# A causal attention and FFN block: the rotary partner made by a partition shuffle, one product moved to GpSimd, wider transposes of the maxima

## The chip, the cores and the metric

One NeuronCore of a Trainium2 chip runs the whole kernel. The metric is the device time of one execution in microseconds (us). The other seven cores are not used.

## The reference

A batch of 8 sequences, 512 tokens, 128 channels, goes through attention with 16 heads of 8 dimensions, a residual and a layer norm, then through a linear layer with block-quantised operands (FP6 grid, blocks of 32), a residual and a second layer norm. Cut to what matters for the change:

```python
q_c = einsum(q_lat, Wq_up_c); q_e = einsum(q_lat, Wq_up_e)      # 4 + 4 dimensions a head; k alike

def _apply_rope(x, cos, sin):
    x1 = x[..., 0::2]
    x2 = x[..., 1::2]
    rot = jnp.stack((-x2, x1), axis=-1).reshape(x.shape)         # the partner of each dimension
    return x * cos[None, None] + rot * sin[None, None]

q = jnp.concatenate([q_c, _apply_rope(q_e, cos, sin)], axis=-1)
k = jnp.concatenate([k_c, _apply_rope(k_e, cos, sin)], axis=-1)
scores = jnp.where(causal, q @ k.T * scale, -inf)
y = softmax(scores) @ v
x = layernorm(x + y @ Wc)
x = layernorm(x + ffn(x))                                        # quantised operands
```

## The kernel before

**Layout.** Down and up projection are fused once at the start into one 128x128 matrix for each kind (`w_cer`: C plain, E the half that is to be rotated, R the same half with the two dimensions of each pair exchanged). The partition of such a projection is (query or key, dimension, head), with the head innermost, 16 heads: the partner of a dimension lies 16 partitions away, inside one group of 32. The rotation is E * cos + R * sin (the sign is in the sine table). The result is split into three bf16 parts, whose rows go to DRAM and come back stacked, 72 rows, as `q_stack` and `k_stack`; the matmuls of the scores run on these in bf16.

**Scores twice.** For each group of 4 heads TensorE first computes query-major scores into `sq_ps` (lines 575 and 579), of which VectorE takes the negative row maxima (`neg_max`, line 897); GpSimd splits them into three bf16 parts (`max_parts`, lines 1160 to 1201), TensorE transposes these (the use "mT" of the bank `misc`, line 525), ScalarE copies them out (`maxT`, line 739), and a DMA places them as three more rows under `q_stack`. Then TensorE computes key-major scores, maximum already subtracted, into `sk_ps` (line 600), ScalarE takes the exponential (line 795), GpSimd clears the part above the diagonal (lines 1210 to 1225) and TensorE weighs the values (line 625).

**Order.** A batch is a step `b` of 4 groups `g` (4 heads each) of 11 slots `s`. Every engine runs the same loops and has its work written at fixed places (g, s) in its own program; semaphores join them. While step b attends over batch b, its first groups also finish batches b-1 and b-2 (output transposes, projection, layer norms, linear layer), and its projections prepare batch b+2, so they stand only in steps 0 to 5 of 8; batches 0 and 1 are prepared ahead of the loop. Within slot s, ScalarE, VectorE and GpSimd run the listed extras ahead of that slot's exponential or maximum. On TensorE the uses of `misc` come after the slot's key-major scores and values, and ahead of the query-major scores in even slots.

**One bank for everything small.** The PSUM bank `misc` is used in the order of `misc_uses(b)`: each use waits until the one before has been taken. projE stands at (0, 7), "oT" at (0, 10), "yT" at (1, 1), "attn" at (1, 5), projC at (1, 7), projR at (2, 1), and "mT" at slot 3 of every group.

**Places that the change touches.** Before: VectorE multiplies projE by the cosine at (0, 8) out of PSUM; ScalarE copies projR to `r_sb` at (2, 2); GpSimd does `e_sin` at (2, 4), `e_rot` at (2, 6), `e_rest` at (2, 9); ScalarE rounds `e_rot` to the first part at (2, 8). The second and third parts follow at (0, 0) and (0, 2) of the next step. ScalarE's slots 0 to 3 of group 2 also hold four normalisations `x1` (line 758), whose end VectorE awaits for the block maxima `amax` (line 959) at (2, 4).

Of the kernel before, what the change touches and what calls it, by code (L numbers as in the profile page):

```python
# [22 lines left out]
BF16 = mybir.dt.bfloat16  # L23
# [5 lines left out]
P = 128  # L29
# [5 lines left out]
HG = 4  # L35
# [24 lines left out]

def misc_uses(b):

    uses = [(0, 1, "xqT"), (0, 3, "mT"), (0, 5, "ffn"),
            (0, 7, "projE"), (0, 10, "oT"),
            (1, 1, "yT"), (1, 3, "mT"), (1, 5, "attn"), (1, 7, "projC"),
            (2, 1, "projR"), (2, 3, "mT"),
            (2, 10, "oT"), (3, 3, "mT"), (3, 6, "v")]
    if b == NB - 1:
        uses += [(3, 6, "xqT"), (3, 9, "ffn")]
    if b == NB:  # L70
        uses = [use for use in uses if use[2] not in ("xqT", "ffn")]
    return uses
# [35 lines left out]
def use_count(what, b, g):  # L108

    n = GROUPS * b + g  # L110
    return {"projC": b + 3, "projE": b + 3, "projR": b + 3, "v": b + 2,
            "yT": b, "attn": b, "xqT": b - 1 + (g == 3), "ffn": b - 1 + (g == 3), "mT": n + 2, "oT": 2 * b + g // 2}[what]


def use_happens(what, b, g):
    n = GROUPS * b + g
    if what == "mT":
        return is_group(n + 1)
    if what == "oT":
        return is_group(n - 1)  # L120
    if what in ("projC", "projE", "projR"):
        return is_later(b + 2)
    if what == "v":
        return is_next(b + 1)
    return is_inner(b - (2 if what in ("xqT", "ffn") and g < 3 else 1))
# [36 lines left out]
def build(nc, x, xT_dram, downT, up, wc, ffn_w, ffn_b, rotary, out):  # L162
    with ExitStack() as ctx:
        def sb(name, shape, dt=F32):
            return ctx.enter_context(nc.sbuf_tensor(name, shape, dt))
# [17 lines left out]
        r_sb = sb("r_sb", [P, T])  # L183
# [5 lines left out]
        max_parts = [sb(f"max_parts{i}", [P, PARTS * HG * TB], BF16) for i in range(2)]  # L189
# [61 lines left out]
        mT_ps = misc[0:PARTS * HG * TB, 0:P // 2].bitcast(BF16)  # L251
# [22 lines left out]
        c_parts_ready = sem("c_parts_ready")  # L274
        e_sin_ready = sem("e_sin_ready")
# [185 lines left out]
        def _(pe):  # L461
# [46 lines left out]
            def use_misc(i, b, par):  # L508
# [5 lines left out]
                if what in ("projC", "projE", "projR"):  # L514
                    kind = ("projC", "projE", "projR").index(what)
# [170 lines left out]
        def _(act):  # L686
# [32 lines left out]
            def step(b, par):  # L719
                for g in range(GROUPS):  # L720
                    n = GROUPS * b + g
                    for s in range(SLOTS):
                        if (g, s) == (2, 2) and is_later(b + 2):
                            act.wait_ge(bank_ready["projR"], b + 3)
                            reached(act, e_sin_ready, b)
                            nc.scalar.activation(r_sb[:], misc[:], ACT.Copy).then_inc(bank_taken["projR"], 1)
# [9 lines left out]
                        if (g, s - 1, "mT") in misc_uses(b) and is_group(n + 1):  # L736
                            act.wait_ge(bank_ready["mT"], n + 2)
                            reached(act, max_rows_placed, 16 * n)
                            nc.scalar.activation(maxT[(g + 1) % 2][:, :], mT_ps, ACT.Copy) \  # L739
                              .then_inc(bank_taken["mT"], 1)  # L740
# [21 lines left out]
                        if is_later(b + 2):  # L762

                            cnt = b + 3
                            if (g, s) == (1, 10):
                                act.wait_ge(bank_taken["projC"], cnt)
                                nc.scalar.activation(c_parts[par][:, 1, :], c_rest[:], ACT.Copy) \
                                  .then_inc(c_mid_ready, 1)
                            if (g, s) == (2, 8):
                                act.wait_ge(e_rot_ready, cnt)  # L770
                                reached(act, e_written, 16 * ROW_WRITES * (b + 1))
                                nc.scalar.activation(e_parts[par][:, 0, :], e_rot[:], ACT.Copy) \
                                  .then_inc(e_hi_ready, 1)
# [34 lines left out]
        def _(dve):  # L808
# [107 lines left out]
            def step(b, par):  # L916
                for g in range(GROUPS):
                    n = GROUPS * b + g
                    for s in range(SLOTS):
# [20 lines left out]
                        if (g, s) == (0, 8) and is_later(b + 2):  # L940
                            dve.wait_ge(bank_ready["projE"], b + 3)
                            reached(dve, e_rot_ready, b + 2)
                            nc.vector.tensor_tensor(e_cos[:], misc[:], cos_sb, ALU.mult) \
                              .then_inc(bank_taken["projE"], 1)
# [182 lines left out]
        def _(pool):  # L1127
# [11 lines left out]
            pool.memset(neg_half[:], -0.5)  # L1139

# [39 lines left out]
            def step(b, par):  # L1180
                for g in range(GROUPS):
                    n = GROUPS * b + g
                    for s in range(SLOTS):
                        if s == 0 and is_group(n + 1):
# [16 lines left out]
                            nc.gpsimd.tensor_tensor(mp[:, 2 * w:], max_rest[:], mp[:, w:2 * w], ALU.subtract) \  # L1201
# [46 lines left out]
                        if is_later(b + 2):  # L1248
# [6 lines left out]
                            if (g, s) == (2, 4):  # L1255
                                pool.wait_ge(bank_taken["projR"], cnt)
                                reached(pool, e_rot_ready, cnt - 1)
                                nc.gpsimd.tensor_tensor(e_sin[:], r_sb[:], sin_sb, ALU.mult) \
                                  .then_inc(e_sin_ready, 1)
                            if (g, s) == (2, 6):  # L1260
                                pool.wait_ge(e_sin_ready, cnt - 2)
                                pool.wait_ge(bank_taken["projE"], cnt)
# [3 lines left out]
                            if (g, s) == (2, 9):  # L1266
# [96 lines left out]
```

## Time and profile before

| what | value |
|---|---|
| three runs, us | 411.11, 411.3, 415.7 (median 411.3) |
| profiled execution: its own time, us | 412.58 |
| its span from first to last instruction, us | 411.1 |
| TensorE busy | 362.3 us, 88% |
| VectorE busy | 315.7 us, 77% |
| ScalarE busy | 250.5 us, 61% |
| GpSimd busy | 209.9 us, 51% |
| mean granted TensorE clock | 0.936 of full speed |

The engine times are sums over the span; the execution's own time is 1.5 us more than the span. The chain of waits follows the work that ended last back to the start; a piece that stands in it is one on whose end the end of the execution depended, with everything else as it was.

### The profile page before, as it was taken

What the parts mean: (1) busy time and instruction counts of PE and PEld (TensorE: products, weight loads), DVE (VectorE), ACT (ScalarE), POOL (GpSimd) and SP (SyncE); (2) the same over time, 40 slices, a digit from 0 to 9 for tenths busy, and PEclk for the clock granted to TensorE, in tenths of its full rate; (3) what the DMA queues carried; (4) which work ended last, traced back from release to release, by engine and by line L of the source; (5) the groups of instructions that cost most, each with busy time, mean ns of one, the idle gap of its engine ahead of it and who ended that gap; (6) DMA issues with size and microseconds to landing.
All of it is one profiled execution on the core that took longest, in us unless ns stands there. A gap on an engine that the chain in (4) does not pass through costs nothing.

```text
span 411.1 us, 8103 instructions
## 1 busy us (share of the span) xinstructions
PE 362.3 (88%) x2829; PEld 189.3 (46%) x2869; DVE 315.7 (77%) x541; ACT 250.5 (61%) x497; POOL 209.9 (51%) x394
## 2 busy tenths in 40 slices
PE   8815997999999999999999999999999999987642
PEld 5412443455544554455455544554455444542422
DVE  3665774667799878978897889788978798859485
ACT  1220174766786678667867786677777676768400
POOL 9700133534385648564856467645855435445313
PEclk9865598999999999999999999999999999999956
DMA  8278347513751365336532654267405710001000
GB/s 237 57 174 192 105 93 182 117 53 87 177 126 54 79 169 125 85 78 148 118 85 83 168 118 104 54 158 149 108 28 138 171 31 27 3 4 53 2 26 26
DMA packets 31704, 40.99 MB, mean 100 GB/s; under 512 B 4128, under 2 KB 28064, under 8 KB 29504
## 3 DMA queue, kind: packets, MB, share of 16 engines
q1 hardware_dynamic: 30832, 39.69, 40.2%
q10 hardware_dynamic: 832, 0.79, 0.8%
q8 instruction: 23, 0.38, 0.4%
q14 instruction: 17, 0.14, 0.1%
HBM read 25.40 MB, written 14.68 MB: 97 GB/s over the span
## 4 chain that ended last, share of the span: by engine, by line
PE 50%; DVE 29%; DMA 6%; issue 6%; ACT 5%; POOL 2%; ACTq 1%; SPq 0%; POOLq 0%; DVEq 0%
DVE neg_max L897 13%; PE o_ps L625 12%; PE sq_ps L575 12%; PE sk_ps L600 9%; PE sq_ps L579 4%; PE misc L517 4%; DMA q_stack<-maxT 3%; PE misc L549 2%; ACT x L758 2%; DMA k_rows<-e_parts 2%; ACT probs L795 1%; DVE r_even L1001 1%; PE misc L540 1%; DMA q_stack<-q_rows 1%; DVE amax L959 1%
## 5 line engine op out<-in xcount | busy, mean ns | idle before, releaser
L897 DVE TENSOR_REDUCE neg_max<-sq_ps 128x2 f32<-128x1024 f32 (+2 forms) x192 | 195.2, 1038 | 57.8 <-PE sq_ps L579 56.6
L795 ACT ACTIVATE probs<-sk_ps 128x512 f32<-128x512 f32 x320 | 183.2, 595 | 66.2 <-PE sk_ps L600 62.1
L575 PE MATMUL sq_ps<-k_stack,q_stack 72*128 72x512 bf16 (+3 forms) x512 | 119.1, 313 | 10.5 <-DVE neg_max L897 6.1
L600 PE MATMUL sk_ps<-q_stack,k_stack 128*128 128x128 bf16 (+3 forms) x494 | 109.4, 299 | 9.2 <-ACT probs L795 5.5
L1210 POOL TENSOR_SCALAR_AFFINE_SELECT probs<-probs 128x512 f32<-128x512 f32 x64 | 45.3, 708 | 111.3 <-ACT probs L795 111.3
L625 PE MATMUL o_ps<-probs,v_aug 128*32 128x512 f32 (+3 forms) x1024 | 89.3, 445 | 1.3 <-POOL probs L1210 0.2
L575 PEld LDWEIGHTS sq_ps<-k_stack,q_stack 72*128 72x128 bf16 x512 | 46.9, 100 | 74.0 <-issue 29.4
L579 PE MATMUL sq_ps<-neg_mask,ident_bf 128*128 128x128 bf16 (+2 forms) x330 | 80.2, 243 | 0.0
L600 PEld LDWEIGHTS sk_ps<-q_stack,k_stack 128*128 128x128 bf16 x512 | 42.4, 97 | 49.6 <-ACT probs L795 18.8
L579 PEld LDWEIGHTS sq_ps<-neg_mask,ident_bf 128*128 128x128 bf16 x352 | 35.6, 101 | 5.6 <-issue 0.3
L625 PEld LDWEIGHTS o_ps<-probs,v_aug 128*32 128x32 f32 x1024 | 22.4, 108 | 26.3 <-issue 20.5
L1160 POOL TENSOR_SCALAR max_parts<-neg_max 128x16 bf16<-128x16 f32 x32 | 6.6, 205 | 53.4 <-DVE neg_max L897 53.4
L739 ACT ACTIVATE maxT<-misc 48x128 bf16<-48x128 bf16 x32 | 8.6, 267 | 22.8 <-PE misc L525 22.8
L1219 POOL TENSOR_SCALAR_AFFINE_SELECT probs<-probs 128x512 f32<-128x512 f32 x32 | 20.5, 640 | 0.7 <-ACT probs L795 0.7
L1223 POOL TENSOR_SCALAR_AFFINE_SELECT probs<-probs 128x512 f32<-128x512 f32 x32 | 20.7, 648 | 0.0
L517 PE MATMUL misc<-xT,w_cer 128*128 128x512 f32 x36 | 19.4, 620 | 0.0
L747 ACT ACTIVATE out_sb<-r,shift,rstd 128x128 f32<-128x128 f32 x28 | 13.4, 488 | 8.0 <-POOL shift L1177 8.0
L758 ACT ACTIVATE x<-r,shift,rstd 128x128 f32<-128x128 f32 x28 | 13.6, 486 | 4.5 <-POOL shift L1177 4.5
L1167 POOL TENSOR_TENSOR rstd<-var_eps,neg_half 128x4 f32<-128x4 f32 x14 | 14.2, 1017 | 1.2
L820 DVE BATCH_NORM_STATS2 stats<-r 128x6 f32<-128x128 f32 x56 | 12.2, 281 | 0.5
L789 ACT ACTIVATE o_sb<-o_ps 128x512 f32<-128x512 f32 x16 | 9.6, 597 | 4.9 <-PE o_ps L625 4.2
L525 PEld LDWEIGHTS misc<-ident_bf,max_parts 128*48 128x48 bf16 x32 | 3.2, 99 | 19.6 <-issue 19.6
(158 smaller groups left out, 404.5 us busy)
## 6 DMA issues: line engine op xcount, KB each, us to landing
k_stack<-k_rows SPq DMA_DIRECT2D x15, 576.0 KB
q_stack<-q_rows SPq DMA_DIRECT2D x45, 192.0 KB
k_rows<-c_parts SPq DMA_DIRECT2D x24, 192.0 KB, 3.3
k_rows<-e_parts SPq DMA_DIRECT2D x21, 192.0 KB, 3.2
xT<-in_xT_dram SPq DMA_DIRECT2D x8, 256.0 KB, 2.7
x_res<-in_x_dram SPq DMA_DIRECT2D x8, 256.0 KB, 3.0
out_dram<-out_sb SPq DMA_DIRECT2D x7, 256.0 KB, 3.7
probs<-in_downT_dram SPq DMA_DIRECT2D x3, 512.0 KB, 5.9
```

Source lines behind the costliest of these rows:

```text
L517: mm = pe.matmul(misc[:], w_cer[:, kind, :], xT[par][:], start=True, stop=True)
L575: pe.matmul(bank[:, i * width:(i + 1) * width], q[0:STACK, h, qb * P:(qb + 1) * P], k[0:STACK, h, 0:width], start=(i == 0), stop=False, sk ...
L579: mm = pe.matmul(diag, ident_bf[:], neg_mask[:, 0:nh, :], start=False, stop=True, skip_group_check=True)
L600: mm = pe.matmul(ps_t[:, col:col + T - kb * P], k[:, h, kb * P:(kb + 1) * P], q[:, h, kb * P:T], start=True, stop=True, skip_group_check=True)
L625: mm = pe.matmul(o_ps[VW * j:VW * (j + 1), q0:q1], v_aug[par][:, kb, HG * g + j, :], p_t, start=(s == 0 and g % 2 == 0), stop=(s == 6 and ...
L758: ins = nc.scalar.activation(x1[:, t, :], r1[:, t, :], ACT.Identity, bias=shift[0][:, t:t + 1], scale=rstd[0][:, t:t + 1])
L795: nc.scalar.activation(probs[g % 2][:, s // 2, half:half + T], sk_ps[s % 2][:], ACT.Exp, scale=SCALE).then_inc(exp_ready, 1)
L897: nc.vector.tensor_reduce(dst, src, AX.X, ALU.max, negate=True).then_inc(sq_taken, 1)
L1167: nc.gpsimd.tensor_tensor(rstd[i][:], var_eps[i][:], neg_half[:], ALU.pow) \
L1210: nc.gpsimd.affine_select(out=d, in_=d, compare_op=ALU.is_ge, fill=0.0, base=0, pattern=[[0, 2], [0, 2], [1, P]], channel_multiplier=-1) \
L1219: nc.gpsimd.affine_select(out=d, in_=d, compare_op=ALU.is_ge, fill=0.0, base=0, pattern=[[0, HG], [1, P]], channel_multiplier=-1) \
L1223: nc.gpsimd.affine_select(out=d, in_=d, compare_op=ALU.is_ge, fill=0.0, base=0, pattern=[[0, HG], [1, P]], channel_multiplier=-1) \
```

## The change

Inside the loop the projection R is no longer made. ScalarE copies projE out of PSUM to `e_sb` at (0, 8). VectorE makes the partner at (0, 9) with `stream_shuffle`, which exchanges partition r with r ^ 16 inside each group of 32. GpSimd multiplies `e_sb` by the cosine at (0, 10), `e_swap` by the sine at (1, 2), and adds at (1, 5). ScalarE's first part moves from (2, 8) to (2, 4) and GpSimd's `e_rest` from (2, 9) to (2, 6). The two batches that are prepared ahead of the loop keep their three projections. Besides, `max_parts` is 128 columns wide with zeros behind column 48 (two memsets at the start), so that the "mT" transpose is 128x128; ScalarE still reads the first 48 rows of it.

```diff
+PAIR_SWAP = [row ^ H for row in range(2 * H)]
...
-            (2, 1, "projR"), (2, 3, "mT"),
+            (2, 3, "mT"),
...
-        r_sb = sb("r_sb", [P, T])
+        e_sb = sb("e_sb", [P, T])
+        e_swap = sb("e_swap", [P, T])
...
-        max_parts = [sb(f"max_parts{i}", [P, PARTS * HG * TB], BF16) for i in range(2)]
+        max_parts = [sb(f"max_parts{i}", [P, P], BF16) for i in range(2)]
...
-        mT_ps = misc[0:PARTS * HG * TB, 0:P // 2].bitcast(BF16)
+        mT_ps = misc[:, 0:P // 2].bitcast(BF16)
...
-                        if (g, s) == (2, 2) and is_later(b + 2):
-                            act.wait_ge(bank_ready["projR"], b + 3)
-                            reached(act, e_sin_ready, b)
-                            nc.scalar.activation(r_sb[:], misc[:], ACT.Copy).then_inc(bank_taken["projR"], 1)
+                        if (g, s) == (0, 8) and is_later(b + 2):
+                            act.wait_ge(bank_ready["projE"], b + 3)
+                            reached(act, e_cos_ready, b)
+                            reached(act, e_swapped, b)
+                            nc.scalar.activation(e_sb[:], misc[:], ACT.Copy).then_inc(bank_taken["projE"], 1)
...
-                            nc.scalar.activation(maxT[(g + 1) % 2][:, :], mT_ps, ACT.Copy) \
+                            nc.scalar.activation(maxT[(g + 1) % 2][:, :], mT_ps[0:PARTS * HG * TB, :], ACT.Copy) \
...
-                            if (g, s) == (2, 8):
+                            if (g, s) == (2, 4):
                                 act.wait_ge(e_rot_ready, cnt)
...
-                        if (g, s) == (0, 8) and is_later(b + 2):
-                            dve.wait_ge(bank_ready["projE"], b + 3)
-                            reached(dve, e_rot_ready, b + 2)
-                            nc.vector.tensor_tensor(e_cos[:], misc[:], cos_sb, ALU.mult) \
-                              .then_inc(bank_taken["projE"], 1)
+                        if (g, s) == (0, 9) and is_later(b + 2):
+                            dve.wait_ge(bank_taken["projE"], b + 3)
+                            reached(dve, e_sin_ready, b)
+                            nc.vector.stream_shuffle(e_swap[:], e_sb[:], PAIR_SWAP).then_inc(e_swapped, 1)
...
+            for i in range(2):
+                pool.memset(max_parts[i][:], 0.0)
...
-                            if (g, s) == (2, 4):
-                                pool.wait_ge(bank_taken["projR"], cnt)
+                            if (g, s) == (0, 10):
+                                pool.wait_ge(bank_taken["projE"], cnt)
                                 reached(pool, e_rot_ready, cnt - 1)
-                                nc.gpsimd.tensor_tensor(e_sin[:], r_sb[:], sin_sb, ALU.mult) \
+                                nc.gpsimd.tensor_tensor(e_cos[:], e_sb[:], cos_sb, ALU.mult) \
+                                  .then_inc(e_cos_ready, 1)
+                            if (g, s) == (1, 2):
+                                pool.wait_ge(e_swapped, cnt - 2)
+                                nc.gpsimd.tensor_tensor(e_sin[:], e_swap[:], sin_sb, ALU.mult) \
                                   .then_inc(e_sin_ready, 1)
-                            if (g, s) == (2, 6):
+                            if (g, s) == (1, 5):
+                                pool.wait_ge(e_cos_ready, cnt - 2)
                                 pool.wait_ge(e_sin_ready, cnt - 2)
-                                pool.wait_ge(bank_taken["projE"], cnt)
                                 reached(pool, e_parts_ready, cnt - 1)
                                 nc.gpsimd.tensor_tensor(e_rot[:], e_cos[:], e_sin[:], ALU.add) \
                                   .then_inc(e_rot_ready, 1)
-                            if (g, s) == (2, 9):
+                            if (g, s) == (2, 6):
                                 pool.wait_ge(e_hi_ready, cnt)
```

## Rows read from the trace of the kernel before

**Rows 1.** The page's first part, for TensorE: busy time, share of the span, instructions.

```profile
PE 362.3 (88%) x2829; PEld 189.3 (46%) x2869; DVE 315.7 (77%) x541; ACT 250.5 (61%) x497; POOL 209.9 (51%) x394
```

**Rows 2.** Chain of waits, step b=3: start us, us, piece.

```profile
183.30 0.91 PE misc L517 x2
...
194.39 0.93 PE misc L517 x2
...
198.82 0.93 PE misc L517 x2
...
201.65 0.70 DVE amax L959
...
204.89 1.14 DVE neg_max L897
```

**Rows 3.** The same chain: TensorE around the transposes of step b=3.

```profile
186.00 0.22 PE sk_ps L600
...
188.09 0.45 PE misc L534 x4
...
190.20 0.17 PE misc L525
190.36 0.32 PE sk_ps L600
```

**Rows 4.** Chain of waits over the whole span, longest pieces only.

```profile
61.63 6.99 DMA q_stack<-maxT
...
72.50 0.91 PE misc L517 x2
...
217.89 0.99 PE o_ps L625 x8
...
260.65 0.99 PE o_ps L625 x8
...
303.41 0.99 PE o_ps L625 x8
...
345.03 0.99 PE o_ps L625 x8
```

**Rows 5.** Chain of waits in step b=6, which has no projections.

```profile
325.78 0.02 ACT x L758
...
328.90 0.70 DVE amax L959
```

**Rows 6.** ScalarE's timeline, step b=3: start us, us, line, operation [idle before <-releaser].

```profile
197.70 0.49 ACT L758 ACTIVATE x<-r,shift,rstd 128x128 f32<-128x128 f32 x1 [0.27 <-POOL shift L1177]
...
199.77 0.60 ACT L726 ACTIVATE r_sb<-misc 128x512 f32<-128x512 f32 x1 [0.23 <-PE misc L517]
...
201.13 0.49 ACT L758 ACTIVATE x<-r,shift,rstd 128x128 f32<-128x128 f32 x1
...
202.14 1.74 ACT L795 ACTIVATE probs<-sk_ps 128x512 f32<-128x512 f32 x3
...
206.05 0.63 ACT L772 ACTIVATE e_parts<-e_rot 128x512 bf16<-128x512 f32 x1 [0.58 <-POOL e_rot L1264]
```

**Rows 7.** TensorE in the timeline of step b=3, slot 7 of group 2.

```profile
204.40 0.22 PE L579 MATMUL sq_ps<-neg_mask,ident_bf 128*128 128x128 bf16 x1
```

**Rows 8.** VectorE's timeline, step b=3.

```profile
184.61 0.68 DVE L943 TENSOR_TENSOR e_cos<-misc,rotary_sb 128x512 f32<-128x512 f32 x1
...
187.05 0.49 DVE L911 TENSOR_TENSOR y<-misc,inv_sum 128x128 f32<-128x128 f32 x2
```

**Rows 9.** GpSimd's timeline, step b=3.

```profile
186.98 0.21 POOL L1160 TENSOR_SCALAR max_parts<-neg_max 128x16 bf16<-128x16 f32 x1 [0.39 <-DVE neg_max L897]
...
187.97 0.22 POOL L1201 TENSOR_TENSOR max_parts<-max_rest,max_parts 128x16 bf16<-128x16 f32 x1
```

**Rows 10.** Groups by line and shape, GpSimd: busy us, mean ns.

```profile
L1264 POOL TENSOR_TENSOR e_rot<-e_cos,e_sin 128x512 f32<-128x512 f32 x6 | 10.2, 1701 | 0.5
...
L1258 POOL TENSOR_TENSOR e_sin<-r_sb,rotary_sb 128x512 f32<-128x512 f32 x6 | 7.6, 1274 | 0.0
```

More of the change, by code:

```diff
@@ L110, in use_count @@
     n = GROUPS * b + g
-    return {"projC": b + 3, "projE": b + 3, "projR": b + 3, "v": b + 2,
+    return {"projC": b + 3, "projE": b + 3, "v": b + 2,
             "yT": b, "attn": b, "xqT": b - 1 + (g == 3), "ffn": b - 1 + (g == 3), "mT": n + 2, "oT": 2 * b + g // 2}[what]
@@ L120, in use_happens @@
         return is_group(n - 1)
-    if what in ("projC", "projE", "projR"):
+    if what in ("projC", "projE"):
         return is_later(b + 2)
@@ L274, in build @@
         c_parts_ready = sem("c_parts_ready")
+        e_swapped = sem("e_swapped")
+        e_cos_ready = sem("e_cos_ready")
         e_sin_ready = sem("e_sin_ready")
@@ L513, in use_misc @@
                     pe.wait_ge(bank_taken[before[0]], before[1])
-                if what in ("projC", "projE", "projR"):
-                    kind = ("projC", "projE", "projR").index(what)
+                if what in ("projC", "projE"):
+                    kind = ("projC", "projE").index(what)
                     pe.wait_ge(xT_loaded, 16 * (b + 3))
@@ L1200, in step @@
                             pool.wait_ge(max_mid_ready, m + 1)
-                            nc.gpsimd.tensor_tensor(mp[:, 2 * w:], max_rest[:], mp[:, w:2 * w], ALU.subtract) \
+                            nc.gpsimd.tensor_tensor(mp[:, 2 * w:3 * w], max_rest[:], mp[:, w:2 * w], ALU.subtract) \
                               .then_inc(max_parts_ready, 1)
```

## The prediction

> **What bounds the kernel now.** I read the page's busy shares first: TensorE is busy 88% of the span, VectorE 77% [rows 1]. Both shares are averages over stretches with different limits, so the chain of waits has to say which stretch belongs to whom. In a middle step such as b=3 it has two halves. From the start of group 0 to slot 1 of group 2 it runs along TensorE without a hole, and all three projections stand in it, 0.91 to 0.93 us each [rows 2]. Behind projR it goes over ScalarE (the copy `r_sb` and the last normalisations of x1 [rows 6]), at 201.65 to VectorE's `amax`, and stays on VectorE up to the next step, whose first long TensorE piece starts at 217.89 [rows 2, 4]. So a step is 42.8 us (217.89 to 260.65) [rows 4]: about 25 us of TensorE, 2 of ScalarE, 15 of VectorE. What falls away on TensorE in the first half counts in full; in the second it counts only if it lets `amax` start earlier and VectorE stays fed.
>
> Step 6 is a free experiment, since it makes no projection at all: it takes 41.6 us (303.41 to 345.03) [rows 4], only 1.1 less, though three pieces of 0.92 are gone. There other waits come last. It serves below as a bound.
>
> **projR in step 0.** In step 0 no x1 and no `amax` exist yet. The chain shows a wait for the rows of the maxima (a DMA, 61.63, 6.99 us) and then TensorE again with projR at 72.50 [rows 4], which lies behind that wait. Nothing new stands in its place: 0.93 saved, nothing if ScalarE's exponentials come last there (bound: 0 to 0.93).
>
> **projR in steps 1 to 5.** Before, x1's four normalisations start at 197.70, released by GpSimd, and the last starts at 201.13. Between them lie `r_sb`, 0.60, and ScalarE's wait of 0.23 for projR [rows 6]. Both go: 0.83. The start of x1 does not move, it hangs on the first half. So `amax` would start at 200.82. Step 6 agrees: 3.12 us from the first x1 piece to `amax` (325.78 to 328.90) [rows 5] against 3.95 in step 3 [rows 2, 6]. The same 0.83.
>
> Does VectorE's half follow? Its length after `amax` is 16.24 us in step 3 [rows 2, 4] and 16.13 in step 6 [rows 4, 5], where GpSimd has no `e_sin`, `e_rot`, `e_rest` and ScalarE no first part. So the most that the emptier GpSimd can give there is 0.11, and the most for a step is 0.94. But the change puts ScalarE's first part, 0.63 [rows 6], at (2, 4), ahead of that slot's exponential, where ScalarE has no hole. That exponential started at 202.14 [rows 6]; it now starts at 202.14 - 0.83 + 0.63 = 201.94, only 0.20 earlier. Queued behind it: TensorE's key scores of slot 6 (they need its bank), the values of slot 6, and the query scores of slots 6 and 7, whose maximum VectorE takes next. TensorE finished these at 204.62 [rows 7], VectorE took them at 204.89 [rows 2]: 0.27 of slack. VectorE can therefore be 0.20 + 0.27 = 0.47 earlier there, and behind it the first part is gone from (2, 8), so ScalarE is no longer last. With the 0.11 I take 0.6 a step, between ends of 0.20 and 0.94: 5 x 0.6 = 3.0. `e_rest` comes to (2, 6), beside VectorE's product `t_q`. There `e_rot` stood before, and took 1.70 where `e_sin`, a product of the same size, took 1.27 [rows 10]: the two engines hinder each other by some 0.4. Before it was GpSimd that waited; if it is now VectorE, 0.4 of the 0.6 goes, which is the lower end.
> The Trainium skill (GPSIMD Engine Reference, Specifications) has both engines share their way to SBUF when a VectorE instruction has two SBUF inputs. If that alone decided, the sum would come to rival 1's time.
>
> **The wide transposes.** In step 3 the 48-column transpose takes 0.17 of the chain and the next key-scores matmul, 512 columns, 0.32; the same matmul behind a 128x128 transpose takes 0.22 [rows 3]. So 0.10 goes where TensorE turns from the 48-column form to the full one; that it does the same turning into 128x128 from the values' form of 32 columns stays. At 128 columns the 0.32 should read 0.22. The transpose moves the same 128 columns, so I add nothing for it (bounds -0.1 to +0.1 each). On TensorE's stretches of the chain I count 16 such transposes: four in steps 0 and 1 beside those that end in the DMA wait, two in each of the six steps 2 to 7. 16 x 0.10 = 1.6. In VectorE's halves it is worth nothing.
>
> The Trainium skill (TensorEngine Tiling (Array Packing), Key Properties) says that a change of tiling mode drains TensorE. By it two changes around each transpose become one, and the term is the same 1.6; it speaks against whoever reads both the 0.17 and the 0.32 as the price of the narrow form and expects 3.2.
>
> **The handoffs in group 0.** projE's piece ends at 184.21 [rows 2]. ScalarE's copy takes 0.60 as `r_sb` does [rows 6], so the shuffle starts near 184.88 where the cosine product started at 184.61 [rows 8]: 0.27 later. No row shows a shuffle. The nearest is that product, 0.68 for the same 512 columns [rows 8]; I take it. Queued behind the shuffle on VectorE are two maxima, the reciprocals and `y`, which ended at 187.54 [rows 8]; TensorE's transposes of `y` stand in the chain at 188.09 [rows 3]. The slack is 0.55, less the time of the signal, so 0.27 costs 0 to 0.1 a step: 0.2 in all. Were the shuffle free, nothing would be gained, since `y` isn't last. The price from above is in the rivals.
> The Trainium skill (VectorE: DVE Perf Modes, The perf-mode tier table) gives a shuffle one element a cycle, some 2400 ns for 2048; a quarter of that is an estimate of 0.6, with which the sum would be the same.
>
> ScalarE's copy also delays the last two exponentials of group 0 by about 0.3. "oT" fills TensorE there, and the next key scores come at 186.00 [rows 3], so this is hidden; without "oT" (step 0) it is nearly exposed.
>
> GpSimd gets `e_cos`, 1.27 as the sine product [rows 10], ahead of the maxima's split. It was free 0.39 before 186.98, so the split starts near 187.9 instead, and ends near 189.15 instead of 188.19 [rows 9]. TensorE transposes at 190.20 [rows 3]: 1.0 of slack, no cost. `e_sin` and `e_rot` stand ahead of diagonal clearings that are awaited a group later. No DMA moves: the third part is still made at (0, 2), and SyncE's order is the same. The two memsets lie in the start, 0 to 0.3; I take 0.1.
>
> **Sum.** 0.93 + 3.0 + 1.6 - 0.2 - 0.1 = 5.2 us from the execution's own 412.6: 407.4. That execution is 1.3 above the median 411.3, so 406.1.
>
> **Rivals.**
> 1. ScalarE's first part, or `e_rest` in `t_q`'s way, takes it back: only 0.20 of each step survives, 0.93 + 1.0 + 1.6 - 0.3 = 3.2, so 408.1. For it: ScalarE has no hole from 197.70 to the exponentials of slots 4 to 6 [rows 6]. Against: the 0.27 of slack.
> 2. VectorE's half moves whole: 0.93 + 4.7 + 1.6 = 7.2, so 404.1. For it: step 6.
> 3. The wide transposes save nothing, the hole comes from something else: 3.6, so 407.7.
> 4. Slower: the shuffle handles its four groups of 32 partitions one after another, 4 x 0.68 = 2.7. Then `y` comes 2.3 late, TensorE waits some 1.8 at (1, 1) in five steps, 9.0, against 5.2 saved: 3.8 slower, 415.1. It decides from about 2.0 us a shuffle. Against: no 128-partition operation of VectorE here costs by the quarter.
> 5. The change doesn't do what it says for the time: projR only stood in the chain because the wait behind it (GpSimd's shift, or the x1 data) would have come last anyway, and TensorE's freed time turns into idle time: 411.3.
>
> **Chances.** Forecast (404.9 to 407.3) 0.52; rival 1 0.16; rival 2 0.13; rival 3 0.09; rival 4 0.05; rival 5 0.05. The range goes from just under rival 2 to just under rival 5, 403.4 to 410.8; it leaves out rivals 4 and 5 and the tails. Two per cent is 8.2 us, about what a measurement of this kernel can tell from no change. Faster by over that, 0.07, needs more than every term at its best; slower by over that, 0.04, needs a shuffle above 3.5 us; within it 0.89.
>
> **What would show it.** TensorE's line 517 group has 12 records fewer. `amax` starts about 3.1 us behind the first x1 piece in steps 1 to 5 (step 3.95 before). The shuffle has about 0.7. The matmul behind a maxima's transpose reads 0.22 in the chain. The exponential of slot 4 of group 2 stands behind the first part, and the maximum of slot 7 waits for TensorE. A step is about 42.0 us instead of 42.8, and step 6 about 41.4. The forecast is wrong if `y`'s transposes or the x1 pieces wait longer, or if the rows of the maxima arrive later in groups 1 and 2.

## The result, and the profile after

| | this kernel, median (range), us | kernel before, median (range), us | ratio, 95% interval |
|---|---|---|---|
| after | 410.61 (408.12 to 414.8, 20 runs) | 412.32 (410.11 to 417.33, 20 runs) | 0.9942 (0.9914 to 0.9971) |

That is 2.4 us faster by the ratio, where the prediction's sum was 5.2. The ratio compares the executions that were not marked slow (over 1.5% above the fastest of their kernel: one of after, two of before), so it is not that of the medians, whose difference is 1.7. The single executions spread over some 7 us in either kernel, more than the change is worth. The median, 410.61, still lies inside the forecast range, 0.2 below its slow end. The profiled execution took 409.24, its span 407.7 (before: 412.58 and 411.1). On the whole page almost nothing moves, TensorE excepted, which loses 5 us of work [rows 1]:

```profile
PE 357.1 (88%) x2817; PEld 186.1 (46%) x2857; DVE 316.3 (78%) x547; ACT 248.3 (61%) x497; POOL 212.7 (52%) x402
```

Twelve TensorE records have gone and the share of busy time is still 88%: the page can't say where the gain went. The chain of waits can. Its large pieces over the whole span, as in [rows 4]:

```profile
62.91 7.20 DMA q_stack<-maxT
...
174.77 0.99 PE o_ps L631 x8
...
216.99 1.00 PE o_ps L631 x8
...
259.23 1.00 PE o_ps L631 x8
...
301.46 0.99 PE o_ps L631 x8
...
342.85 1.00 PE o_ps L631 x8
```

A middle step is 216.99 to 259.23, 42.2 us, where it was 42.8; step 6 is 41.4 where it was 41.6. Inside step b=3 the same chain, to be laid beside [rows 2, 3]:

```profile
182.83 0.91 PE misc L523 x2
...
185.72 1.00 PE o_ps L631 x8
...
187.59 0.56 PE misc L540 x4
...
189.81 0.16 PE misc L531
189.97 0.22 PE sk_ps L606
...
200.68 0.27 ACT maxT L746
200.95 0.52 ACT e_parts L779
201.47 0.49 ACT probs L802
202.00 0.39 PE sk_ps L606
202.39 0.79 PE o_ps L631 x16
...
203.87 1.23 DVE neg_max L904
205.10 0.68 DVE pow L978
```

Three things are to be seen. The key scores behind the wide transpose read 0.22, before 0.32. The transposes of `y` read 0.56 for four, before 0.45. And behind the last `x1`, ScalarE's first part `e_parts` stands in the chain, then that slot's exponential, then TensorE's key scores, values and query scores, and only then VectorE's maximum of slot 7: a new stretch over three engines. VectorE's timeline of the same stretch, with the line of the shuffle (start, us, operation, in brackets the idle time before it and who ended it):

```profile
184.41 0.01 DVE L950 LOAD_MASK_SELECT e_swap<-e_sb  x1 [0.19 <-ACT e_sb L733]
184.41 0.74 DVE L950 STREAM_SHUFFLE e_swap<-e_sb 128x512 f32<-128x512 f32 x1
...
186.88 0.49 DVE L918 TENSOR_TENSOR y<-misc,inv_sum 128x128 f32<-128x128 f32 x2
...
200.34 0.69 DVE L965 TENSOR_REDUCE amax<-x 128x16 f32<-128x512 f32 x1
...
202.68 0.95 DVE L974 TENSOR_TENSOR t_q<-x,mx_inv 128x512 f32<-128x512 f32 x1
203.87 1.23 DVE L904 TENSOR_REDUCE neg_max<-sq_ps 128x2 f32<-128x1024 f32 x1 [0.24 <-PE sq_ps L585]
```

The shuffle of 512 columns takes 0.74. The maximum of slot 7 waits 0.24 for TensorE, so that `t_q`, VectorE's product for the quantisation, which takes 0.95 beside GpSimd's `e_rest`, isn't what is last.

I cut each step at four places: the first value matmul of group 0, the first x1 piece, the start of `amax`, the start of slot 7's maximum. Mean over steps 2 to 5, from the starts in the first trace of each, in us:

| kernel | step | group 0 to x1 | x1 to amax | amax to slot 7 | slot 7 to next step |
|---|---|---|---|---|---|
| before | 42.76 | 22.64 | 3.94 | 3.16 | 13.02 |
| after | 42.23 | 22.52 | 3.12 | 3.53 | 13.05 |

The second part is the projection and its copy gone (0.82), the third is 0.37 given back, the fourth doesn't move.

### The profile page after: what moved, and what is told of

The parts are those of the page before. It is cut to its first block, busy times and chain, and to the rows that moved or that the text cites. A ratio compares the mean times of both kernels' runs of the same rounds, so it can differ in the third digit from the quotient of the medians.

```text
span 407.7 us, 8086 instructions
## 1 busy us (share of the span) xinstructions
PE 357.1 (88%) x2817; PEld 186.1 (46%) x2857; DVE 316.3 (78%) x547; ACT 248.3 (61%) x497; POOL 212.7 (52%) x402
## 4 chain that ended last, share of the span: by engine, by line
PE 49%; DVE 25%; ACT 9%; issue 6%; POOL 5%; DMA 4%; ACTq 1%; POOLq 0%; SPq 0%; DVEq 0%
PE sq_ps L581 12%; PE o_ps L631 12%; DVE neg_max L904 12%; PE sk_ps L606 9%; ACT probs L802 4%; PE sq_ps L585 4%; ACT x L765 2%; DMA q_stack<-maxT 2%; POOL rstd L1175 2%; PE misc L546 2%; PE misc L555 2%; DMA k_rows<-e_parts 1%; DVE r_even L1007 1%; PE misc L523 1%; PE misc L535 1%
## 5 line engine op out<-in xcount | busy, mean ns | idle before, releaser
L581 PE MATMUL sq_ps<-k_stack,q_stack 72*128 72x512 bf16 (+3 forms) x512 | 120.4, 316 | 10.4 <-DVE neg_max L904 7.7
L1218 POOL TENSOR_SCALAR_AFFINE_SELECT probs<-probs 128x512 f32<-128x512 f32 x64 | 44.1, 689 | 97.4 <-ACT probs L802 97.4
L631 PE MATMUL o_ps<-probs,v_aug 128*32 128x512 f32 (+3 forms) x1024 | 88.4, 442 | 1.3 <-POOL probs L1218 0.2
L746 ACT ACTIVATE maxT<-misc 48x128 bf16<-48x128 bf16 x32 | 8.6, 268 | 21.2 <-PE misc L531 21.2
L1227 POOL TENSOR_SCALAR_AFFINE_SELECT probs<-probs 128x512 f32<-128x512 f32 x32 | 20.5, 640 | 0.7 <-ACT probs L802 0.7
L1231 POOL TENSOR_SCALAR_AFFINE_SELECT probs<-probs 128x512 f32<-128x512 f32 x32 | 20.7, 648 | 0.0
L523 PE MATMUL misc<-xT,w_cer 128*128 128x512 f32 x24 | 12.9, 620 | 0.0
L531 PEld LDWEIGHTS misc<-ident_bf,max_parts 128*128 128x128 bf16 x32 | 3.1, 98 | 19.6 <-issue 19.6
```

Source lines behind the costliest of these rows:

```text
L523: mm = pe.matmul(misc[:], w_cer[:, kind, :], xT[par][:], start=True, stop=True)
L581: pe.matmul(bank[:, i * width:(i + 1) * width], q[0:STACK, h, qb * P:(qb + 1) * P], k[0:STACK, h, 0:width], start=(i == 0), stop=False, sk ...
L631: mm = pe.matmul(o_ps[VW * j:VW * (j + 1), q0:q1], v_aug[par][:, kb, HG * g + j, :], p_t, start=(s == 0 and g % 2 == 0), stop=(s == 6 and ...
L1218: nc.gpsimd.affine_select(out=d, in_=d, compare_op=ALU.is_ge, fill=0.0, base=0, pattern=[[0, 2], [0, 2], [1, P]], channel_multiplier=-1) \
L1227: nc.gpsimd.affine_select(out=d, in_=d, compare_op=ALU.is_ge, fill=0.0, base=0, pattern=[[0, HG], [1, P]], channel_multiplier=-1) \
L1231: nc.gpsimd.affine_select(out=d, in_=d, compare_op=ALU.is_ge, fill=0.0, base=0, pattern=[[0, HG], [1, P]], channel_multiplier=-1) \
```

## The experiments

Each set ran on one chip and shared its runs of the kernel before. The diffs are against the kernel after, unless said otherwise.

**Again, for the size.** The kernel after ran unchanged in three more sets, the kernel before against itself in two timed ones and once for a profile alone.

> The changed kernel once more, as a measure for the others and for what differs between two profiles of one program. Theory A (the steady steps give 0.54 us each, and the first 1.2 us that the changed kernel's profile lost before step 0's projE is chance of the clock): the ratio to the kernel before is 0.992 to 0.996, and the place of step 0's projE (54.8 before, 56.0 after) moves by 0.5 us or more against the first profile. Theory B (something of the change makes the start longer): projE stands at 56.0 again, within 0.2.

> The kernel before once more, for a second profile. Theory A: TensorE's clock rises for good in the start at another moment than in the first profile (51.6 us) and the first weighing of values stands later than 57.2, at 58 to 60, as in all five profiles of changed kernels; then the 1.2 us that the first two profiles differ by there is chance. Theory B: 57.2 again, and the start is slower by the change. Middle steps 42.76 in either.

> The changed kernel a third time. In the traces the loop is 3.7 us shorter than before (ratio 0.991), but the timed runs gave 0.9942 and 0.9958. Theory A (spread of the runs, in which the start and the clock's falls move): 0.990 to 0.996, and over the three sets a mean near 0.993. Theory D (something real of 1 to 2 us outside the loop): 0.994 to 0.997 once more.

> The kernel before timed against itself: what this comparison gives for no change. Ratio 0.997 to 1.003; steps 42.76 and 41.62 in the trace; start of the first query scores anywhere from 32.7 to 36.6.

> The changed kernel a fourth time. Its loop is 3.6 us shorter in every trace (0.9913), three sets of timed runs gave 0.9942, 0.9958 and 0.995. Theory A (chance of start, late rows of the maxima and clock): this set lies at 0.990 to 0.994. Theory D (1 to 2 us are really lost outside the steady steps): 0.994 to 0.997.

> The kernel before against itself again: 0.997 to 1.003. Its trace is the fourth for where the start, step 0 and the steps with late rows of the maxima lie: if theory D is right and it is the start, the first value weighing stands before 58 here and behind it in d1.

| | this, us | before, us | ratio, 95% |
|---|---|---|---|
| after, second set | 411.24 | 413.6 | 0.9958 (0.9921 to 0.9995) |
| after, third set | 411.8 | 413.74 | 0.995 (0.9916 to 0.9983) |
| after, fourth set | 410.82 | 413.91 | 0.9946 (0.9915 to 0.9978) |
| before, profile only | 411.43 (one run) | | |
| before, third set | 414.06 | 413.74 | 1.0019 (0.9982 to 1.0057) |
| before, fourth set | 413.03 | 413.91 | 0.9974 (0.9943 to 1.0004) |

Four sets of after agree on 0.9942 to 0.9958, some 2.1 us. The first was no accident. The third and fourth lie where the expectations put a real loss outside the steady steps (0.994 to 0.997), the fourth above what they gave to chance alone (0.990 to 0.994). Since four profiles of each kernel exist, the stretches can be averaged:

| stretch (mean of four traces), us | before | after | difference | forecast |
|---|---|---|---|---|
| start, to the first values of group 1 of step 0 | 58.33 | 58.97 | +0.64 | +0.1 |
| the rest of step 0 | 32.13 | 32.40 | +0.27 | -1.13 |
| step 1 | 42.01 | 41.48 | -0.53 | -0.76 |
| steps 2 to 5 | 171.34 | 169.18 | -2.16 | -3.04 |
| steps 6 and 7 | 80.88 | 80.43 | -0.45 | -0.40 |
| tail | 26.72 | 26.72 | 0.00 | 0 |
| span | 411.40 | 409.15 | -2.25 | -5.23 |

The loop from step 1 on gains 3.1 of the forecast 4.2; step 0 gains nothing on average; the start is 0.6 longer. The first two traces of each kernel had this so evenly (58.47 and 58.51 for 57.19 and 57.21) that it looked like the change's. The third and fourth of before then gave 60.22 and 58.70, and the fourth of after 57.97. And 0.45 of the 0.64 is already there where VectorE ends `c_parts` of batch 0 (on average at 19.64, before at 19.20); what the chain runs over up to that point is the same in both kernels. So most of it is chance; the experiment on the memsets asks about the rest.

**The transposes alone, and the change without them.** The diff is that of the narrow kernel; wide only is the opposite edit, made in the kernel before.

```diff
-        max_parts = [sb(f"max_parts{i}", [P, P], BF16) for i in range(2)]
+        max_parts = [sb(f"max_parts{i}", [P, PARTS * HG * TB], BF16) for i in range(2)]
...
-        mT_ps = misc[:, 0:P // 2].bitcast(BF16)
+        mT_ps = misc[0:PARTS * HG * TB, 0:P // 2].bitcast(BF16)
...
-            for i in range(2):
-                pool.memset(max_parts[i][:], 0.0)
```

> The change with the maxima's transposes left at 48 columns, without the two memsets. By the term of the prediction (0.10 for each of 16 transposes on TensorE's stretches) the key scores behind them read 0.32 again, a middle step takes 0.2 more than with the full change (42.4 against 42.2), and the execution 1.6 us more, ratio to before 0.996 to 1.000. Rival (the hole isn't due to the form): no difference to the full change beyond 0.5 us.

> The kernel before with only the 128-column transposes and their two memsets. By the same term: 0.22 behind the transpose, middle steps 42.56 instead of 42.76, step 6 41.4 instead of 41.6, the whole 1.6 us less, ratio 0.996. If the two memsets cost in the start (theory B), the first query scores come 0.2 to 0.4 later and the ratio is 0.997 or above.

Narrow: 412.2, ratio 0.9955 (0.9925 to 0.9985), a little below the 0.996 to 1.000 that was expected. Wide only: 413.38, 1.001 (0.9985 to 1.0034), where 0.996 was. By the steps both show the term where it was put. The chain of the narrow kernel, step 3:

```profile
192.89 0.17 PE misc L531
193.05 0.32 PE sk_ps L606
```

The 0.32 is back. Its steps 2 to 4 are 42.47 against 42.23 of after, step 6 is 41.63 against 41.40; wide only has 42.55 and 41.41 where before has 42.76 and 41.62. So it is 0.2 a step of two transposes, as forecast. The timed runs don't show it: six steps of 0.2 should give wide only a ratio of 0.997, which its interval leaves out. Its trace has the span of the first of before, 411.1: the six steps are 1.3 us shorter, and the start is 1.57 longer (58.76 for 57.19), by the spread described above. Whether the same hides the gain in the timed runs is open.

**The first part back at its old place**, and GpSimd's `e_rest` with it.

```diff
-                            if (g, s) == (2, 4):
+                            if (g, s) == (2, 8):
...
-                            if (g, s) == (2, 6):
+                            if (g, s) == (2, 9):
```

> The change with ScalarE's first part back at (2, 8) and GpSimd's e_rest back at (2, 9); shuffle, products and sum stay where the change has them. Theory C (ScalarE's first part ahead of slot 4's exponential and e_rest beside t_q hold the second half back): slot 4's exponential is 0.5 earlier against x1, t_q reads 0.68 instead of 0.95, VectorE's maximum of slot 7 doesn't wait for TensorE, and a middle step takes 41.8 to 42.0 instead of 42.2, the whole 1.0 to 2.0 less than the full change. Rival: what is saved there is given back at slots 8 and 9, where the first part again delays the last exponentials and e_rest meets VectorE's powers; step 42.1 to 42.3.

412.03, ratio 0.9959 (0.992 to 0.9998); steps 42.57 (one with late rows of the maxima, 43.32, left out), worse than after. The stretch from `amax` to slot 7 falls from 3.53 to 3.02 as it should, but the stretch behind it grows from 13.05 to 13.89. VectorE, then GpSimd, in that trace, step 3:

```profile
206.58 0.68 DVE L974 TENSOR_TENSOR t_q<-x,mx_inv 128x512 f32<-128x512 f32 x1
207.25 1.23 DVE L904 TENSOR_REDUCE neg_max<-sq_ps 128x2 f32<-128x1024 f32 x1
...
209.18 1.27 DVE L982 TENSOR_SCALAR pow<-pow 128x512 f32<-128x512 f32 x1
```

```profile
208.83 1.33 POOL L1281 TENSOR_TENSOR e_rest<-e_rot,e_parts 128x512 f32<-128x512 f32 x1
```

`t_q` is back at 0.68 and the maximum no longer waits. Now it is the second `pow`, 0.43 in the kernel after, that takes 1.27: it ends only after `e_rest` (210.16). So the two moved pieces do hold slot 7 back where they are, and the old places are worse, because `e_rest` falls on a VectorE operation there too. The rival had the place right; the time is above what either expected (41.8 to 42.0, or 42.1 to 42.3). No run moves the first part alone. By the trace of after its share before slot 7 would be the 0.24 for which the maximum waits; the other 0.27 of the 0.51 would stay with `t_q`, which `e_rest` lengthens.

**Both away from `amax`.** ScalarE has holes in group 1. The shuffle goes behind `y`, the first part and `e_rest` to (1, 7), the memsets behind the other constants.

```diff
-                        if (g, s) == (0, 9) and is_later(b + 2):
+                        if (g, s) == (1, 2) and is_later(b + 2):
...
-                            if (g, s) == (2, 4):
+                            if (g, s) == (1, 7):
...
-                            if (g, s) == (2, 6):
+                            if (g, s) == (1, 7):
...
-            for i in range(2):
-                pool.memset(max_parts[i][:], 0.0)
...
+            for i in range(2):
+                pool.memset(max_parts[i][:], 0.0).then_inc(zeros_set, 1)
+            pool.wait_ge(zeros_set, 9)
```

> The change with four moves: the shuffle at (1, 2) where VectorE waits for TensorE, ScalarE's first part and GpSimd's e_rest at (1, 7) where both wait, the memsets behind all that the start waits for. Theory C: neither y, nor slot 4's exponential, nor t_q, nor a power is delayed. From x1's start to VectorE's maximum of slot 7 6.1 us instead of 6.65 (7.2 before), transposes of y 0.45 instead of 0.56, a middle step 41.5 to 41.8 instead of 42.2 (42.76 before), the whole 2.5 to 3.5 less than the full change, ratio to before 0.985 to 0.991. Rival: GpSimd's e_rest at (1, 7) delays the clearing of slot 8 and with it the norm's scale, and so x1's start by up to 1.2; step 42.2 or more.

> The change with shuffle, first part, e_rest and memsets moved off, a second set: its steps 2 to 5 are 41.63 against 42.76 and 42.23. Ratio to before 0.984 to 0.990, and 2.0 to 3.5 us below d1.

406.77, ratio 0.988 (0.9833 to 0.9928), and in another set 408.15, 0.9862 (0.9811 to 0.9913): the fastest version here, some 5.3 us under before. Steps 41.63, as expected (41.5 to 41.8). ScalarE and GpSimd, step 3, and below them VectorE where the wait was:

```profile
189.81 0.63 ACT L779 ACTIVATE e_parts<-e_rot 128x512 bf16<-128x512 f32 x1
190.81 0.60 ACT L802 ACTIVATE probs<-sk_ps 128x512 f32<-128x512 f32 x1 [0.37 <-PE sk_ps L606]
```

```profile
190.52 1.16 POOL L1282 TENSOR_TENSOR e_rest<-e_rot,e_parts 128x512 f32<-128x512 f32 x1 [0.74 <-ACT e_parts L779]
```

```profile
199.57 0.67 DVE L974 TENSOR_TENSOR t_q<-x,mx_inv 128x512 f32<-128x512 f32 x1
200.28 1.23 DVE L904 TENSOR_REDUCE neg_max<-sq_ps 128x2 f32<-128x1024 f32 x1
```

The first part lies ahead of a wait of ScalarE, `e_rest` beside no VectorE product, and slot 7's maximum waits for nobody. The step's parts are 22.46, 3.12, 3.01 and 13.04: this is the 0.5 that after gives back in each step. The four moves were made together; only the shuffle and the memsets were also tried alone.

**The shuffle alone.** Only its place, (1, 2) for (0, 9).

> The full change with only the shuffle moved from (0, 9) to (1, 2). If it is the shuffle that delays y: transposes of y read 0.45 in the chain instead of 0.56, and a middle step is 42.1 instead of 42.2. Rival: the maximum of slot 3 comes 0.7 later and TensorE waits for it at slot 6: step 42.2 or more.

> The change with only the shuffle at (1, 2), now timed. By its trace 0.11 in each of five steps: 0.5 us below d1, which the spread of the runs may hide; ratio 0.988 to 0.996.

One run of 407.0, then timed 409.83, ratio 0.9895 (0.9851 to 0.9939). Steps 42.13, 0.10 less than after, all of it ahead of x1 (22.41 for 22.52), and the transposes of `y` again read:

```profile
185.60 0.44 PE misc L540 x4
```

So the shuffle at (0, 9) cost 0.11 a step, just over the 0 to 0.1 that the prediction gave for it. The timed ratio promises more than 0.10 a step (0.6 in all); its interval reaches to that of after.

**The memsets.** The last five lines of the edit above, alone.

> The full change with only the two memsets behind all that the start waits for. Theory B (they cost in the start): first query scores 0.2 to 0.5 earlier against the last of the start's other memsets, whole 0.3 to 1.0 less than the full change. Theory A: nothing beyond the spread of the runs, ratio 0.993 to 0.997; steps 42.2 in either.

> The change with the memsets behind all that the start waits for, again. Before: 0.9922 where the full change had 0.9942 and 0.9958. Theory B (the memsets cost in the start): again 0.5 us or more below c1. Theory A: the difference to c1 has either sign, since in every trace so far the start's projections, not GpSimd's memsets, ended last.

408.75, ratio 0.9922 (0.989 to 0.9953), then 413.4, 0.9972 (0.9929 to 1.0015). The first looked like a find. The second, on another chip, took it back; their mean, 0.9947, is that of after. The traces had said so: with the memsets early GpSimd's last one ends at 18.26, without them at 17.98, and what ScalarE's queue waits for there is VectorE's `c_parts` and `e_parts` of batch 0, of which the first alone ends anywhere from 18.2 to 21.3 in the traces of both kernels. The start up to group 1 averages 58.8 in eight traces with the memsets early, 58.5 in the four where they stand behind the constants, within kernels that each spread over 3 us. The 0.6 of the table above isn't shown to be the change's.

**projR alone, in the kernel before.** The projection and its copy leave, GpSimd's `e_sin` reads `e_cos` in place of `r_sb`. This kernel leaves out the partners of batches 2 to 7, so it measures the term and replaces nothing.

```diff
-            (2, 1, "projR"), (2, 3, "mT"),
+            (2, 3, "mT"),
...
-                        if (g, s) == (2, 2) and is_later(b + 2):
-                            act.wait_ge(bank_ready["projR"], b + 3)
-                            reached(act, e_sin_ready, b)
-                            nc.scalar.activation(r_sb[:], misc[:], ACT.Copy).then_inc(bank_taken["projR"], 1)
...
-                                pool.wait_ge(bank_taken["projR"], cnt)
-                                nc.gpsimd.tensor_tensor(e_sin[:], r_sb[:], sin_sb, ALU.mult) \
+                                pool.wait_ge(bank_taken["projE"], cnt)
...
+                                nc.gpsimd.tensor_tensor(e_sin[:], e_cos[:], sin_sb, ALU.mult) \
```

> The kernel before without projR in the loop and without its copy; the sine product reads the cosine product in its place, so the partners of batches 2 to 7 are wrong data. Nothing else is moved, and the transposes stay at 48 columns. It gives the projR term alone, without shuffle, without ScalarE's first part at (2, 4), with GpSimd's work at its old places. By the prediction's own bounds a middle step is 0.83 to 0.94 shorter: 41.8 to 41.95 instead of 42.76. Rival: GpSimd's sum and e_rest, at (2, 6) and (2, 9), meet VectorE's powers as with the first part back at (2, 8), and part is lost: 42.1 to 42.4. Step 0: 0.9 less than 33.3 by the prediction, 0.3 by what the change gave.

410.32, ratio 0.9903 (0.9865 to 0.9942): 4.0 us. Steps 42.14 (one with late rows of the maxima, 42.89, left out), parts 22.64, 3.12, 3.36, 13.02. That is 0.62 a step. The full change without its wide transposes has 0.29 (42.47 for 42.76): what was moved to make the partner in another way costs half of what the projection gave, 0.11 ahead of x1, 0.17 between `amax` and slot 7, 0.04 behind it. The 0.82 appears in full, and 0.20 of it is given back before slot 7. VectorE and GpSimd, step 2:

```profile
158.71 1.07 DVE L964 TENSOR_TENSOR t_q<-x,mx_inv 128x512 f32<-128x512 f32 x1
159.71 1.21 DVE L893 TENSOR_REDUCE neg_max<-sq_ps 128x2 f32<-128x1024 f32 x1
```

```profile
157.96 1.28 POOL L1254 TENSOR_TENSOR e_sin<-e_cos,rotary_sb 128x512 f32<-128x512 f32 x1
```

`e_sin` began before `t_q` and ended at 159.24; `t_q` waits inside itself, 1.07 for 0.68. No first part is at (2, 4) here, so a GpSimd product that starts before `t_q` costs by itself; in rival 1 it was `e_rest`. The step came out where the rival expectation had it (42.1 to 42.4), and the place was another: `t_q`, while the second `pow` takes 0.74 as in before.

## Why the prediction was wrong in size

**projR in steps 1 to 5, as a saving on ScalarE: right.** 0.83 forecast, 0.82 measured in after, wide transposes or not, and in the kernel without projR alone. (The "15 of VectorE" in a step is 16.2 by the prediction's own rows; nothing hangs on it.)

**What is late next: right place, one term wrong.** The prediction had the exponential of slot 4 behind the first part and VectorE 0.47 earlier at slot 7; it is 0.45 (0.82 less 0.37). That the maximum of slot 7 would wait for TensorE is in the trace. The step "With the 0.11 I take 0.6 a step" failed: the 0.11 was read off step 6, where GpSimd has none of this work; behind slot 7 nothing was gained (13.02 before, 13.05 after). The 0.6 is 0.42, over five steps 0.9 of the missing 3 (5.23 less 2.25 in the table of stretches). The upper end, 0.94, was a real one: the kernel with both moved off gets 0.95 (0.82 and 0.15, less 0.02 behind slot 7).

**projR in step 0: the larger miss.** The step "Nothing new stands in its place: 0.93 saved" failed. 0.93 and two transposes were booked, and the first part at (2, 4), which the change puts into step 0 as well, was priced for steps 1 to 5 only. Here is the chain of step 0 behind the DMA wait in the second trace of after, where TensorE's clock stayed at its full level:

```profile
73.99 0.18 PE misc L531
...
74.36 0.62 ACT e_parts L779
74.98 0.49 ACT probs L802
...
75.52 0.39 PE sk_ps L606
75.91 0.79 PE o_ps L631 x16
```

From the transpose to the last values 1.92; the third trace of before, at the same clock, has:

```profile
75.92 0.17 PE misc L525
76.09 0.32 PE sk_ps L600
...
77.51 0.79 PE o_ps L625 x16
```

1.59. So 0.33 comes back here. Of projR's 0.93 another 0.22 goes to the exponentials ahead of those values, whose key scores read 0.39 for 0.22: from the end of the wait to the second values, 3.39 for 4.10. With 0.11 for the next transpose, all that lies behind the wait is 0.49 shorter (19.91 for 20.40 to the first values of step 1) and not 1.13. The runs bear out the 0.33: where TensorE's clock fell behind the wait, this stretch takes 21.2 to 21.3 in the three other traces of after, and 20.8 to 21.0 in the three traces of kernels that have the first part elsewhere.

Then the wait itself. The transfer of the rows of the maxima is issued 4.44 behind the start of the stretch in both kernels and lands when the queue gives it: after 5.9 to 7.0 in the four traces of before (6.55 on average), after 6.9 to 7.2 in those of after (7.06). This 0.5 uses up what was left of the gain. Whether the change has a part in it isn't shown: the two variants of before have 7.18 and 7.24, the versions of after anything from 6.57 to 8.01. TensorE works for 4.8 us of the wait and then stands idle for 1.1 to 2.5 in these eight traces, so work taken off it while the transfer is under way would gain nothing. The average is blurred further by two clock levels: step 0 takes 33.3 in before and 32.8 in after in the traces with a fall of the clock behind the wait (two of four, and three of four), 30.9 and 31.15 in those without.

**The wide transposes: right in size**, 0.2 a step in both kernels, 0.45 for steps 6 and 7 against 0.40. Rival 3 falls. What the rows show is 0.10 less behind each transpose. By the Trainium skill (TensorEngine Tiling (Array Packing), Key Properties) a change of tiling mode drains TensorE; one change fewer agrees with the rows.

**The handoffs.** `y`'s transposes: 0.0 to 0.1 forecast with 0.2 in all, measured 0.11 in each step and 0.55 in all. From projE's piece to the end of `y` it is 4.54 for 4.24: the shuffle starts 0.27 later, as forecast, and takes 0.74, not the 0.68 of the product. So less of the slack of 0.55 was free than the prediction took. Hidden as forecast: `e_cos` ahead of the maxima's split (the split ends at 188.52, TensorE transposes at 189.81), `e_sin`, `e_rot`. In step 1, ScalarE's copy does stand in the chain, though "oT" follows there:

```profile
98.28 0.93 PE misc L523 x2
...
99.23 0.60 ACT e_sb L733
99.83 0.50 ACT probs L802
...
100.36 0.60 PE misc L535 x4
```

It costs nothing even so: from projE's piece to that of "oT" it is 2.08 in both kernels (98.28 to 100.36; before, 97.58 to 99.66).

**The rivals.** Rival 1's time, 408.1, a gain of 3.2, is the nearest of the faster ones to the measured 2.4, and its mechanism is there in part: the first part is last, `e_rest` lengthens `t_q` by 0.27 without being last. It is not the rival's size, though: 0.42 of a step survives, not 0.20, and the rest of the loss lies in step 0 and the start, where rival 1 saw none. Rival 4 falls: no shuffle by quarters. Rival 2 is what moved off comes close to.

**What remains.** Five steps of 0.18 less gain (0.9), `y` (0.35 beyond its term), step 0 (1.13 forecast, 0.5 at equal clock, and none on the mean) explain 1.9 to 2.7 of the 3.0 that are missing between the traces. The rest lies in the start, mostly ahead of anything that the change touches.

## What to carry to other kernels

When work is taken off an engine, follow the instructions that were moved in the same edit into every iteration, the first ones too: an operation put in the one stretch where its engine has no hole gave back a third of what the removed one freed. What an engine saves while a transfer is under way for which it will wait anyway is worthless, and the length of such a wait can vary by as much as the saving: book what lies behind the landing. (Whether a saving ahead of the issue counts, no run here asked.) Where single executions spread over 1%, average the same stretches over several traces of each kernel before a gain of half a per cent is explained, and repeat a surprising set on another chip.

## What the runs showed of the hardware

For some operations VectorE and GpSimd exclude each other, and who began later waits. In before GpSimd's `e_rot` began 0.01 behind `t_q` and took 1.79 in step 3 (1.70 on average [rows 10], 1.27 at its new place). In after it is VectorE that waits: `t_q` goes from 0.68 to 0.95, where `e_rest` had 0.40 left to run, and to 1.07 in the kernel without projR, where `e_sin` had 0.53 left; the second `pow` goes from 0.43 to 1.27 where `e_rest` had 0.98 left. The delay is each time the rest of GpSimd's instruction less some 0.13. The prediction took from "Before it was GpSimd that waited" no rule for who waits, though the trace of before has the other case too, with 0.46 left and a delay of 0.32 (step 3, VectorE, then GpSimd):

```profile
206.39 0.74 DVE L976 TENSOR_SCALAR pow<-pow 128x512 f32<-128x512 f32 x1
```

```profile
205.98 0.88 POOL L1210 TENSOR_SCALAR_AFFINE_SELECT probs<-probs 128x512 f32<-128x512 f32 x1
```

Not every operation is hit. Over the 18 traces `amax` began 57 times with over 0.3 of a GpSimd instruction left to run, the shuffle 20 times, the maxima of 1024 columns, read from PSUM, 351 times: they took 0.69, 0.73 to 0.75 and at most 1.23, no longer than without GpSimd. The Trainium skill (SBUF — State Buffer, SBUF: two separate sides) says this of the pair of ports that both engines share: it is an exclusive lock for the whole instruction, the first to start has it, and on VectorE's side the operations with two SBUF inputs or in a 2-port mode take it. The traces agree on `t_q`, which has two such inputs, with the delay as sized above.

The start of the program isn't repeatable: over 18 traces group 1 of step 0 began between 56.2 and 60.9. TensorE's granted clock rose to its full level at some 51 to 56 us. Behind the wait of step 0 it fell to the lower level (1.2 GHz) for 3 us and more in thirteen traces and not in five. It goes with the length of the wait: TensorE had stood idle for 1.07 to 2.13 us of it in the five, and for 2.05 to 3.26 in the thirteen. The stretch 72 to 90 us in the first trace of after, then in the second (us, PE, PEld, DVE, ACT and POOL busy, granted clock, DMA share, GB/s):

```profile
72.00:90.00 18.00, 17.39 (x146) 9.16 (x146) 10.88 (x13) 11.63 (x23) 5.97 (x11) 0.92 0.38 76
```

```profile
72.00:90.00 18.00, 17.42 (x153) 8.86 (x158) 12.40 (x15) 13.31 (x27) 6.67 (x12) 1.00 0.41 91
```

With the clock at 0.92 here, that step is 1.7 us longer: 1.4 of it behind the wait, 0.3 in the wait. In some steps the rows of the maxima of group 2 come late as well, and in either kernel; then the step is 0.1 to 1.3 us longer:

```profile
105.17 6.87 DMA q_stack<-maxT
```

(the fourth trace of after, step 1: 42.23 for 41.1).
